# A hybrid block in one program: attention's own weights are set up first, the other weights are quantised and turned in pieces between its tiles, and the mask is written in four quarters

**Profile.** The page is one execution under the profiler, slowest core; times in us unless marked ns, Lnnn a source line. Parts: engine busy times, 40 slices in busy tenths (PEclk is TensorE's granted clock), DMA queues, the critical chain, the costliest instruction groups (busy, mean ns, idle before and its releaser), DMA issues. The chain is left out here.

```text
span 1063.3 us, 21057 instructions
## 1 busy us (share of the span) xinstructions
PE 905.0 (85%) x7814; PEld 743.4 (70%) x7814; DVE 870.8 (82%) x1527; ACT 541.4 (51%) x901; POOL 455.1 (43%) x585
## 2 busy tenths in 40 slices
PE   0479999999999858999999958777672789999998
PEld 0358888888888646899898834343341578899897
DVE  8847777777777659999999848999955699999996
ACT  2436777676776534444444345655422444444433
POOL 6221111111110057777776501333233677777763
PEclk9969999999999969999999979999886899999999
DMA  9000000000000000000000000000000000000001
GB/s 298 25 1 3 2 2 2 3 2 2 2 2 2 2 1 1 1 1 2 1 2 1 1 1 0 2 0 0 1 0 0 1 11 21 21 21 20 22 15 35
DMA packets 14624, 14.08 MB, mean 13 GB/s; under 512 B 2498, under 2 KB 14272, under 8 KB 14528
## 3 DMA queue, kind: packets, MB, share of 16 engines
q1 hardware_dynamic: 14528, 12.79, 3.8%
HBM read 8.59 MB, written 4.19 MB: 12 GB/s over the span
## 5 line engine op out<-in xcount | busy, mean ns | idle before, releaser
L240 PE MATMUL psum<-guT_hi,f_hi 128*128 128x512 f32 (+1 forms) x384 | 156.1, 406 | 13.8 <-DVE f_lo L958 13.5
L242 PE MATMUL psum<-guT_hi,f_lo 128*128 128x512 f32 (+1 forms) x384 | 145.2, 378 | 0.0
L241 PE MATMUL psum<-guT_lo,f_hi 128*128 128x512 f32 (+1 forms) x384 | 144.9, 377 | 0.0
L374 POOL TENSOR_TENSOR f_y<-f_in,f_inv 128x960 f32<-128x960 f32 (+2 forms) x72 | 118.6, 1647 | 58.0 <-DVE f_inv L991 58.0
L382 POOL TENSOR_TENSOR f_q<-f_q,f_s 128x960 f32<-128x960 f32 (+2 forms) x72 | 118.7, 1649 | 5.2 <-DVE f_q L1007 5.2
L1148 DVE TENSOR_REDUCE a_max<-psum 128x4 f32<-128x512 f32 x128 | 83.1, 671 | 37.6 <-PE psum L824 37.6
L438 POOL TENSOR_TENSOR a_small<-a_small,minus_half 128x1 f32<-128x1 f32 x32 | 17.6, 549 | 221.4 <-DVE a_small L1120 221.4
L509 ACT ACTIVATE f_hi<-psum 128x1024 fp32r<-128x1024 f32 x56 | 57.5, 1028 | 87.1 <-PE psum L692 87.1
L590 ACT ACTIVATE a_E<-a_E 128x512 f32<-128x512 f32 x128 | 80.5, 631 | 37.3 <-DVE a_E L1157 37.0
L489 ACT ACTIVATE f_in<-xres,f_small 128x256 f32<-128x256 f32 x64 | 38.5, 602 | 116.7 <-POOL f_small L358 116.7
L240 PEld LDWEIGHTS psum<-guT_hi,f_hi 128*128 128x128 f32 x384 | 72.8, 190 | 34.7 <-DVE f_lo L958 25.5
(11 more groups left out here) (198 smaller groups left out, 2561.2 us busy)
## 6 DMA issues: line engine op xcount, KB each, us to landing
xres<-in_L_attn_a_x_dram SPq DMA_DIRECT2D x8, 512.0 KB, 7.4
out_dram<-xres SPq DMA_DIRECT2D x32, 128.0 KB, 1.7
dn_nat<-in_L_ffn_w_down_dram SPq DMA_DIRECT2D x1, 704.0 KB, 6.8
gu_nat<-in_L_ffn_w_gate_dram SPq DMA_DIRECT2D x1, 640.0 KB, 4.5
gu_nat<-in_L_ffn_w_up_dram SPq DMA_DIRECT2D x1, 640.0 KB, 5.7
aq_nat<-in_L_attn_a_Wq_dram SPq DMA_DIRECT2D x1, 256.0 KB, 6.9
ak_nat<-in_L_attn_a_Wk_dram SPq DMA_DIRECT2D x1, 256.0 KB, 7.1
av_nat<-in_L_attn_a_Wv_dram SPq DMA_DIRECT2D x1, 256.0 KB, 7.4
```

Source lines behind the costliest of these rows:

```text
L240: pe.matmul(dst, lhs[0], rhs[0], start=first, stop=False)
L241: pe.matmul(dst, lhs[0], rhs[1], start=False, stop=False)
L242: return pe.matmul(dst, lhs[1], rhs[0], start=False, stop=last)
L374: pool.tensor_tensor(blocks(f_y[g % 2][:, c]), blocks(f_in[g % 2][:, c]), per_block(f_inv[:, b], b.stop - b.start), ALU.mult).then_inc(F[" ...
```

**Old kernel.**

- median of 3 runs: 1065.62 us (1064.88 to 1067.37)
- the profiled execution: its own time: 1065.04 us
- the profiled execution: its span: 1063.3 us
- PE busy: 905.0 us (85%)
- DVE busy: 870.8 us (82%)
- ACT busy: 541.4 us (51%)
- POOL busy: 455.1 us (43%)
- HBM read, written: 8.59 MB, 4.19 MB

**Reference program.**

```python
x = x + attn_a(layernorm(x), Wq, Wk, Wv, Wo, last_k_init, last_v_init)
x = x + ffn(layernorm(x), w_gate, w_up, w_down)
x = x + attn_b(layernorm(x), time_decay, mix_k, mix_v, mix_r, Wk, Wv, Wr, Wo, ln_g, ln_b)
x = x + ffn(layernorm(x), w_gate, w_up, w_down)

def fp4_quant_dequant(x):            # blocks of 16 along the last dimension
    scale = maximum(max(abs(xb)) / 6.0, 1e-12)
    xn = xb / scale
    return GRID[searchsorted(MID, abs(xn))] * sign(xn) * scale
def fp4_linear(x, w): return einsum('bsk,nk->bsn', fp4_quant_dequant(x), fp4_quant_dequant(w))
def ffn(x, w_gate, w_up, w_down):    # 256 -> 704 -> 256
    return fp4_linear(silu(fp4_linear(x, w_gate)) * fp4_linear(x, w_up), w_down)
```

**Modification.**

- `setup_done` and the loop that quantised whole matrices are gone. The loads begin with the first quarter of `x` and the four attention weights; each quarter-row group of `x` has a semaphore of its own.
- Before attention's loop only these four weights are turned (a full 512-column bank each) and split.
- The quantisation is cut into eight pieces (six of 512 columns, two of 704) that go through the steps of attention's loop; the two rounding steps move from DVE to POOL, as three operations, and the memsets of the value tiles too.
- Sixteen more turns, one a step at most, go through bank 4 within the loop, with waits between them and the turning of the probabilities.
- The mask of a bank is written by two products of 64 x 64 with 512 columns in place of one of 128 x 128; even and odd banks use different quarters of the array.
- Variance and shift of attention's layer norm move from DVE to POOL; the order of the pieces within a step changes on each engine.
- The tiles of the setup overlay other memory than attention's now.

```diff
 @block.sync
+            load_x(0)
+            for n, w in (("aq", a_wq), ("ak", a_wk), ("av", a_wv), ("ao", a_wo)):
+                sp.dma_start(nat[n][:, :, :], w.rearrange("(c p) d -> p c d", p=P)).then_inc(w_in["a"], 16)
+            sp.wait_ge(seed_zero, 2)
+            sp.dma_start(k_in[1:WIN, :], k_init.rearrange("w h d -> w (h d)")).then_inc(seed_in, 16)
+            sp.dma_start(v_in[P - W1:P, :], v_init.rearrange("w h d -> w (h d)")).then_inc(seed_in, 16)
+            load_x(1)
+            sp.wait_ge(zeroed, 2)
             (gate and up, then bk, bv, br, bo, load_x(2), down, the vectors, load_x(3) to load_x(7))
 turns
+        for n in ("aq", "ak", "av", "ao"):
+            turns.append(square(n))
+        turn_at = {}
+        for t, entry in ((4, square("bk")), (5, square("bv")),
+                         (7, gate_up_block(0, 0, 0)), (8, gate_up_block(0, 0, 1)), (9, gate_up_block(0, 3, 0)), (10, gate_up_block(0, 3, 1)),
+                         (11, square("br")), (12, square("bo")),
+                         (14, gate_up_block(1, 0, 0)), (15, gate_up_block(1, 0, 1)), (17, gate_up_block(1, 3, 0)), (18, gate_up_block(1, 3, 1)),
+                         (20, down_block((0, 1))), (21, down_block((2, 3))), (22, down_block((4,))), (23, down_block((5,)))):
+            turn_at[t] = len(turns)
+            turns.append(entry)
 @block.tensor, scores
-                for j in range(NQ):
-                    pe.matmul(bank[j][:, :].rearrange("p (h k) -> p h k", h=HQ), ident_b[:, :],
-                              band[:, :].unsqueeze(1).broadcast_to([P, HQ, P]), start=True, stop=False)
+                for j in range(NQ):
+                    mask = band_swap if j % 2 else band
+                    for blk in range(2):
+                        src = (blk + j) % 2
+                        pe.matmul(bank[j][blk * WIN:(blk + 1) * WIN, :].rearrange("p (h k) -> p h k", h=HQ),
+                                  ident_b[src * WIN:(src + 1) * WIN, src * WIN:(src + 1) * WIN],
+                                  mask[src * WIN:(src + 1) * WIN, :].unsqueeze(1).broadcast_to([WIN, HQ, P]),
+                                  start=True, stop=False)
 @block.tensor
+            def weights(t):
+                if t not in turn_at:
+                    return
+                i = turn_at[t]
+                if i == 4:
+                    pe.wait_ge(w_in["b"], 16 * 4)
+                pe.wait_ge(A["pev"], NQ * t + PT_PLACE[2])
+                turn_weights(i, bank[4])
 turn_probs
-                wait(pe, A["pev"], NQ * n + PT_PLACE[j] - 2)
+                if j == 0:
+                    pe.wait_ge(wt_hi, highs(turned_by(n - 1)))
+                    pe.wait_ge(wt_lo, lows(turned_by(n - 1)))
+                    if n > 0:
+                        pe.wait_ge(A["pev"], NQ * (n - 1) + PT_PLACE[2])
+                elif j == 3:
+                    if n > 0:
+                        pe.wait_ge(A["pev"], NQ * (n - 1) + PT_PLACE[1])
+                else:
+                    pe.wait_ge(A["pev"], NQ * n + PT_PLACE[0 if j == 2 else 3])
 the steps of TensorE
                 scores(s - 8)
                 project_out(s - 10)
+                turn_probs(s - 9, 2)
+                turn_probs(s - 9, 1)
                 turn_x(s - 5)
-                turn_probs(s - 9, 1)
-                turn_probs(s - 9, 2)
-                values(s - 9, 3)
                 values(s - 9, 0)
                 values(s - 9, 2)
                 values(s - 9, 1)
+                values(s - 9, 3)
+                weights(s - 9)
+                turn_probs(s - 8, 3)
+                project_keys(s - 6)
                 project_queries(s - 5)
-                project_keys(s - 6)
                 project_values(s - 5)
-                turn_probs(s - 8, 3)
                 turn_probs(s - 8, 0)
                 turn_out(s - 9)
 the steps of VectorE
+                if s == 1:
+                    for i in range(4):
+                        turn_low(i, bank[i])
...
+                piece_inverse(s - 5)
                 values_in(s - 6)
-                shift(s - 4)
+                piece_max(s - 1)
                 out_lo(s - 10)
-                variance(s - 3)
+                stats(s - 3)
                 score_max(s - 8, 3)
+                score_max(s - 8, 2)
+                residual(s - 10)
                 score_max(s - 8, 0)
-                residual(s - 10)
-                score_max(s - 8, 2)
+                mean(s - 3)
+                score_sub(s - 8, 3)
+                score_max(s - 8, 1)
+                score_sub(s - 8, 2)
                 x_lo(s - 5)
-                score_sub(s - 8, 3)
-                stats(s - 2)
+                sums(s - 9)
                 score_sub(s - 8, 0)
-                sums(s - 9)
-                score_max(s - 8, 1)
                 divide(s - 9)
-                mean(s - 2)
-                score_sub(s - 8, 2)
+                weights_low(s - 9)
                 score_sub(s - 8, 1)
 the steps of GpSimd
-            for s in range(NT + 5):
-                share_values(s - 4)
-                rstd(s)
+            for s in range(NT + 11):
+                piece_floor(s - 6)
+                piece_back(s - 8)
+                piece_scale_back(s - 10)
+                piece_scale(s)
+                piece_away(s - 6)
+                variance(s - 1)
+                piece_divide(s - 3)
+                rstd(s - 1)
+                share_values(s - 5, s - 1)
+                shift(s - 1, s - 5)
 the steps of ScalarE
+                weights_high(s - 10)
                 exps(s - 9, 0)
...
+                piece_magnitude(s - 7)
```

More of the change, by code:

```diff
@@ L92, in hybrid_kernel @@
         td = sb("td", [P, DC])
[L95 to L107, removed]
         sa = ExitStack()
@@ L161, in hybrid_kernel @@
         m_o = sb("m_o", [P, TPC, D], F32, sm)
+        st = ExitStack()
+        nat = {n: sb(f"{n}_nat", [P, DC, D], F32, st) for n in wT}
+        gu_nat = sb("gu_nat", [P, 2 * IC * D], F32, st)
+        dn_nat = sb("dn_nat", [P, DC * I], F32, st)
+        QW = 2 * IC * D
+        QT = QW + DC * I
+        q_m = [sb(f"q_m{i}", [P, I], F32, st) for i in range(2)]
+        q_am = sb("q_am", [P, QT // FP4_BLOCK], F32, st)
+        q_inv = sb("q_inv", [P, QT // FP4_BLOCK], F32, st)
+        band_a = sb("band_a", [P, P], BF16, st)
+        band_b = sb("band_b", [P, P], BF16, st)
+        k_in = sb("k_in", [WIN, D], F32, st)
+        v_in = sb("v_in", [P, D], F32, st)
+        st.close()
+        sf = ExitStack()
+        f_small = sb("f_small", [P, 2, 16], F32, sf)
+        f_in = [sb(f"f_in{i}", [P, I + D], F32, sf) for i in range(2)]
+        f_y = [sb(f"f_y{i}", [P, I + D], F32, sf) for i in range(2)]
+        f_q = [sb(f"f_q{i}", [P, I + D], F32, sf) for i in range(2)]
+        f_s = [sb(f"f_s{i}", [P, HB + XB], F32, sf) for i in range(2)]
+        f_inv = sb("f_inv", [P, HB + XB], F32, sf)
+        f_sg = sb("f_sg", [P, I], F32, sf)
+        f_hi = [sb(f"f_hi{i}", [P, IC + DC, P], F32R, sf) for i in range(2)]
+        f_lo = [sb(f"f_lo{i}", [P, IC + DC - 1, P], F32R, sf) for i in range(2)]
+        sf.close()
         sm.close()
-        x_in = sem("x_in")
+        x_in = [sem(f"x_in{t}") for t in range(TPB)]
         zeroed = sem("zeroed")
@@ L169, in hybrid_kernel @@
         const_step = sem("const_step")
-        Q = {n: sem(f"quant_{n}") for n in ("max", "scale", "inv", "y", "m", "t", "q", "w")}
+        Q = {n: sem(f"quant_{n}") for n in ("max", "scale", "inv", "y", "m", "floor", "t", "q", "w")}
         wt_tr = sem("wt_tr")
@@ L245, in both @@
             return pair[0][idx], None if pair[1] is None else pair[1][idx]
[L249 to L275, removed]
@@ L278, in hybrid_kernel, with square @@
-        HW = IC * D
[L279 to L284, removed]
+        turns = []
+        def square(n):
+            return ([(nat[n][:, r, c * P:(c + 1) * P], P, slice(0, P), c * D + r * P) for c in range(DC) for r in range(DC)],
+                    [(wT[n][0][:, :, :].rearrange("p c d -> p (c d)"), slice(0, P), DC * D)],
+                    [] if wT[n][1] is None else
+                    [(wT[n][1][:, :, :].rearrange("p c d -> p (c d)"), wT[n][0][:, :, :].rearrange("p c d -> p (c d)"), slice(0, P), DC * D)],
+                    0)
@@ new lines, in gate_up_block @@
+        def gate_up_block(half, r0, c):
+            parts, width = [], 0
+            for r in range(r0, r0 + 3):
+                rows = P if r < IC - 1 else IL
+                o = (half * IC + r) * D + c * P
+                parts.append((gu_nat[0:rows, o:o + P], rows, slice(0, P), width))
+                width += rows
+            cols = slice(half * I + r0 * P, half * I + r0 * P + width)
+            return (parts, [(guT[0][:, c, cols], slice(0, P), width)], [(guT[1][:, c, cols], guT[0][:, c, cols], slice(0, P), width)],
+                    3 * half + 2 + r0 // 3)
@@ new lines, in down_block @@
+        def down_block(ks):
+            parts = []
```

(160 more changed lines are left out.)

149 lines of the change are left out of this document (74 added, 75 removed).

**Forecast.** Setup was taken as bound by the quantisation chain on DVE and POOL, attention by TensorE. The sum was 1065.6 - 38 + 1 - 16 + 7 + 3 = 1022.6 us; predicted 1022 us, between 1006 and 1038 us.

**Effect.** Run time went down by 2.5%.

The changed kernel takes 1039.4 us (median; 1038.74 to 1040.19), the kernel before 1065.3 us beside it. The ratio is 0.9753, 95% interval 0.9737 to 0.9770: faster by 2.5%, a gain of 25.9 us, but 17 us less gain than forecast and just outside the range. The profiled execution has a span of 1037.4 us against 1063.3 us.

A forecast was written before the change was run, and what follows sets the result against it.

The forecast's parts named there:

- Earlier start: Setup before attention: needing only the first quarter-group of x and four weights, the pipeline starts near 13 us, 38 us earlier.
- the fill: Start of attention's pipeline: filling it gets a little longer, 1 us.
- no step would wait for the quantisation: Attention's loop: nothing of the quantisation should be waited for, since its pieces have many steps to finish in.
- Mask: Attention's mask products on TensorE: four quarters at once take 0.51 us a tile, not 1.02; 16 us less over 32 tiles.
- Sixteen turns and their hand-overs: TensorE in attention: 52 added turns cost 7 us; handing over bank 4 in 16 steps may cost 3 us.
- The rest of attention, about 9.4 us a tile, stays: Attention's steps apart from mask, turns and hand-overs: about 9.4 us a tile, unchanged.
- The strongest way to slower: Attention: quarters do not overlap (+33 us) and each bank 4 turn stalls TensorE by 1 us (+16 us): 1085 us; slower overall 0.03.

**Why the prediction was wrong in size.**

The main cause of the measured gain of 25.9 us is that attention starts earlier: its first statistics come at 15.0 us instead of 51.7 us and its first mask product 38.3 us earlier. With the loads alone put back in their old order the first mask came 16.8 us later and the kernel took 1056.1 us, 16.7 us more, so the start counts nearly one for one. The other 21.5 us of the earlier start were read from the traces and not tried alone. The main cause of the miss (1022 us forecast, 1039.4 us measured) is the new order of work within a step: with the order of before put back on three engines, and all else of the change kept, the kernel took 1027.7 us, 11.7 us less. Below, a step is the time from one tile's first mask product to the next tile's, a turn is one of the sixteen transposings of other weights within attention's loop, and `turn_out` is TensorE's piece just ahead of the mask, the turning of attention's output.

- **Earlier start, 38 us less 1 us for the fill: right in kind, and close in size partly by luck.** The first statistics came at 15.0 us, 2 us later than forecast: behind the split of the four weights, VectorE still had the seeds' copies (0.91 us) and a first maximum of the quantisation (0.69 us) to do. The fill, from these statistics to the first mask, got 1.6 us shorter (18.57 to 16.99 us) where 1 us more was forecast; the granted clock in it was 0.53 before and 1.00 after, for which the forecast had no term. The two misses nearly cancel: 37 us forecast, 38.3 us measured at the first mask. What is loaded ahead of attention besides its four weights is one of eight groups of `x` (512 KB), and not a quarter of it. That no step would wait for the quantisation held too: steps without a turn take 9.60 us both while its pieces run and after.
- **Mask, 16 us: right in kind, too large.** The four quarters do run side by side, and the products fell from 0.96 to 0.55 us a tile, 0.41 us where 0.5 us was forecast. 0.09 us comes back in `turn_out` ahead of the mask. With the old mask put back the kernel took 9.5 us more. The Trainium skill, TensorEngine Tiling (Array Packing), Key Properties, says that tiles work independently and that changing the tiling mode drains TensorE. The trace agrees with the first by the 0.55 us; the longer `turn_out` (0.34 against 0.25 us) fits the second.
- **Sixteen turns and their hand-overs, 10 us: about right.** With the order of before put back, a step with a turn takes 9.51 us and one without 9.03 us, about 7.5 us in sixteen steps. In the changed kernel they seem to cost only 0.17 us each (9.77 against 9.60 us), since they fill a wait.
- **"The rest of attention, about 9.4 us a tile, stays": the step that failed.** TensorE was taken for the bound because it was busy for 96% of the time, so the new order of the lists was given no price at all. In the kernel before no wait of TensorE for another engine shows in attention, so its 9.32 us a step can be taken for the sum of TensorE's pieces. In the changed kernel it is not: VectorE does `x_lo`, the low part of the turned input, only after four maxima and two subtractions, where it was after three maxima before; the projections wait for it (in one step it ends at 281.15 us and they start at 281.20 us); VectorE's copy of the projected values out of PSUM bank 6 follows them; and `turn_out`, the mask and the scores wait for that. This chain is 9.60 us long. Put together, 0.41 us less in the mask and 0.70 us more in the turning of the probabilities (now two groups with a wait in each) and in `turn_out` make the 0.28 us by which a step grew. Moving `x_lo` earlier alone cut steps without a turn to 9.34 us (1036.2 us). Moving the first of the two groups behind the projections alone gave nothing (9.68 us, 1042.5 us; three of its first four steps, at a granted clock of 0.71 to 0.85, took 4.8 us more than the changed kernel's). Both gave 9.30 us and 1031.1 us.

The balance: the 31 steps from the first mask to the last were forecast 6 us shorter (16 us less for the mask, 10 us more for the turns) and became 11 us longer, 17 us apart. With the order put back they take 285.2 us instead of 298.3 us, so 13.1 us of the 17 go with the order. Of these, 2.7 us lie in the first step, where the granted clock was 0.83 in the changed kernel and 1.00 with the order put back; how much of them is the clock's isn't shown. The rest of the 17 us is mostly the mask, worth 0.31 us a step instead of 0.5 (6 us less; with the old mask put back the kernel took 1048.9 us), against turns that cost about 2 us less than the 10. The start gained 1.3 us more than forecast. The part behind the last mask, whose code is the same, took 705.8 us before, 707.1 us in the changed kernel and 709.8 us with the order put back; why it varied wasn't tried.

The strongest way to slower that was forecast had the quarters run one after the other, 33 us more, and each turn stall TensorE by 1 us. The quarters ran side by side, and a turn with its hand-over cost under 0.5 us.

**What to carry to other kernels.**

A change that reorders the lists of several engines needs a price of its own: follow one tile around all engines, add up the chain from one piece back to the same piece of the next tile, and compare it with the sum of the busiest engine's work; the longer one is the step. A high busy share doesn't show which it is, because a matmul's busy time can cover the wait behind it. When two waits stand one behind the other, removing one can only move the time to the other, so test both together before dropping either. Work ahead of a pipeline's first step was worth nearly its whole length here, and the order of the loads was nearly half of it (16.8 of 38.3 us).

**What the runs showed of the hardware that was not expected.**

- Busy time of TensorE hid the waits. In the changed kernel it was busy for 270.98 of 280 us, and with the order of before for 257.95 of 260 us (60 to 320 us), 97% against 99%, while the steps without a turn differed by 6%. Starts told it: four turned probabilities that show as 0.65 us busy ahead of the waiting projection take 0.35 to 0.42 us from their start to that of the next piece in the steps with a weight turn, where nothing waits, and 0.67 us where it waits. The Trainium skill, Perfetto Trace Analysis, Identifying the Most-Contended Engine, holds matmul busy share to be a poor measure of how close a kernel is to its limit, and names the share of peak arithmetic and the weight loads' busy share instead. The traces agree in direction: the weight loads were busy for 225.45 of 280 us (81%) against 219.98 of 260 us (85%).
- Products on quarters of the array run four at a time: eight of 64 x 64 x 512 took 0.55 us, in two rounds of four that start 0.24 us apart (284.56 and 284.80 us); four of 128 x 128 x 512 took 0.96 us. The piece ahead of them got 0.09 us longer, in the changed kernel (0.34 against 0.25 us) and in the one with the old order (0.31 against 0.22 us before).
- The same first step of attention took 7.53 us with the order of before (granted clock 1.00) and 10.19 us in the changed kernel (0.83), and with only a group of turned probabilities moved it took 11.76 us (0.71). From 20 to 30 us TensorE had been busy for 7.89, 7.42 and 7.50 us in these three, and from 30 to 40 us for 7.12, 6.10 and 5.44 us. A kernel that starts its work early can still have its first steps at a lower clock, and two runs should be compared step by step before a difference of some us is laid to an edit.
